# Self attention of a decoder layer: plain fp32 projections and scores in place of split halves, on eight cores

## What was changed

The fp32r halves go from the q, k, v projections and from the scores; what remains of them is in the output projection. Rotary takes its bias and its products straight from PSUM, one q and one k group at a time, and a head is stored as 64 rows (two heads to a tile), so that two heads are scored in the two halves of TensorE's rows. The output projection of batch 0 is made in the first steps of batch 1. q, k, x and v each have a buffer for each batch; the scores use three banks instead of two. The load of cross attention's weights comes after all moves.

```diff
-SEQ = [4 * g + j for j in range(NJ) for g in range(GROUPS)]
+SEQ = list(range(H))
...
-    wqk_hi = early("wqk_hi", [P, KT, 2048], f32r)
-    wqk_lo = early("wqk_lo", [P, KT, 2048], f32r)
+    wqk = early("wqk", [P, KT, 2048])
...
-    q_stack = sb("q_stack", [P, NJ, GROUPS, T], f32r)
-    k_cross = sb("k_cross", [P, NJ, GROUPS, T], f32r)
-    k_padded = sb("k_padded", [P, NJ, GROUPS, T], f32r)
-    v_tok = sb("v_tok", [P, TT, H * HD])
+    xt = [sb(f"xt{b}", [P, KT, T]) for b in range(B)]
+    kq = [sb(f"kq{b}", [P, H // 2, 2, T]) for b in range(B)]
+    v_tok = [sb(f"v_tok{b}", [P, TT, H * HD]) for b in range(B)]
...
+    ring, s_banks = [core.pair[0], core.out], [core.score[0], core.pair[1], core.score[1]]
...
+    XT_STEP, QK_STEP, V_STEP = 1, 2, 10
+
+    LATE = {0: (0, 1), 1: (2, 3), 2: (4, 5), 3: (6,), V_LAG: (7,)}
...
+    def move(queue, b, g, js):
+
+        for j in js:
+            for half in range(2):
+                at = 64 * (j % 2) + 32 * half
+                queue.dma_start(kq[b][at:at + 32, 2 * g + j // 2, :, :],
+                                rotated[32 * j:32 * j + 32, g % 2, half, :, :]).then_inc(moved[g].sem, 16)
...
         def rotate(b, n):
 
-            u = group(n)
-
-            dve.wait_ge(qk_biased_done.sem, qk_biased_done.after(b, n + 1))
-            if n >= 2:
+            dve.wait_ge(qk_ready.sem, qk_ready.after(b, n + 1))
+            if 8 * b + n >= 2:
                 dve.wait_ge(rotated_done.sem, rotated_done.after(b, n - 1))
-            s = n % 2
-            nc.vector.tensor_tensor(rot_b[:, s, :, :], qk_biased[:, s, ::-1, :], tables[:, 1:3, :], ALU.mult)
-            if n >= 3:
-
-                dve.wait_ge(half_lo_done.sem, half_lo_done.after(b, n - 2))
-            nc.vector.tensor_tensor(rotated[:, n % 3, :, :], qk_biased[:, s, :, :],
-                                    tables[:, 0:1, :].to_broadcast([P, 2, T]),
-                                    ALU.mult).then_inc(products_done.sem, 1)
+            s, bank, table = n % 2, projection_bank(b, 1 + n), tables[:, 1 - n % 2, :, :]
+            for half in range(2):
+                at = 8 * (1 - n % 2) + 2 * (n // 2) + half
+                part, bias = bank[:, T * half:T * half + T], bias_qk[:, at:at + 1]
+                nc.vector.scalar_tensor_tensor(straight[:, s, half, :], part, bias, table[:, 0, :],
+                                               ALU.add, ALU.mult)
+                last = nc.vector.scalar_tensor_tensor(crossed[:, s, 1 - half, :], part, bias, table[:, 2 - half, :],
+                                                      ALU.add, ALU.mult)
+            last.then_inc(products_done.sem, 1)
...
             for half in range(2):
-                at = slice(P * (2 * u + half), P * (2 * u + half) + P)
+                at = slice(P * (2 * n + half), P * (2 * n + half) + P)
                 for k in range(KT):
-                    last = three(pj[n % 2][:, T * half:T * half + T],
-                                 (wqk_hi[:, k, at], wqk_lo[:, k, at]),
-                                 (xt_hi[:, k, :], xt_lo[:, k, :]), k == 0, k == KT - 1)
+                    last = mm(bank[:, T * half:T * half + T], wqk[:, k, at], xt[b][:, k, :],
+                              start=(k == 0), stop=(k == KT - 1))
             last.then_inc(qk_ready.sem, 1)
...
             for k in range(KT):
-                last = three((pj[c % 2] if b else first_v_banks[c])[:, :], (xt_hi[:, k, tok], xt_lo[:, k, tok]),
-                             (wv_hi[:, k, at], wv_lo[:, k, at]), k == 0, k == KT - 1)
+                last = mm(projection_bank(b, 9 + c)[:, :], xt[b][:, k, tok], wv[:, k, at],
+                          start=(k == 0), stop=(k == KT - 1))
...
+        def scores_of_two(b, h):
+
+            if h % 4 == 0:
+                pe.wait_ge(*group_moved(b, h // 4))
+            if 16 * b + h >= 3:
                 pe.wait_ge(exp_done.sem, exp_done.after(b, h - 1))
+            elif h == 2:
+                pe.wait_ge(exp_done.sem, exp_done.after(b, 1))
+            two = [(slice(64 * (n % 2), 64 * (n % 2) + 64), s_bank(b, n)) for n in (h, h + 1)]
             for q, keys, at in ((0, P, 0), (1, 2 * P, P)):
                 tok = slice(P * q, P * q + P)
...
+                for r, bank in two:
+                    mm(bank[:, at:at + keys], kq[b][r, h // 2, 1, tok], kq[b][r, h // 2, 0, 0:keys],
+                       start=(q == 0), stop=False)
+            for r, bank in two:
+                mm(bank[:, 0:TRI].rearrange("p (n k) -> p n k", k=P)[:, 0:3:2, :], ident_b[:, :],
+                   mask_b[:, :].unsqueeze(1).to_broadcast([P, 2, P]), start=False,
+                   stop=True).then_inc(s_ready.sem, 1)
...
-            if live and (t > 0 or not first) and t < 15:
-                scores(b, t + 1, first)
+            if live and t % 2 and t < 15:
+                scores_of_two(b, t + 1)
             if more and t == 15:
-                scores(b + 1, 0, False)
+                scores_of_two(b + 1, 0)
...
+            if more and 0 <= t - QK_STEP < 8:
+                project_qk(b + 1, t - QK_STEP)
+            if more and 0 <= t - V_STEP < 4:
+                project_v(b + 1, t - V_STEP)
+            if live and not first:
+                for c in LATE.get(t, ()):
+                    output(b - 1, c)
...
         def start():
             keep_busy(2)
             transpose_xn(0)
-            keep_busy(6)
-            for n in range(8):
-                if n in (0, 2):
-
-                    for part in (n, n + 1):
-                        pe.wait_ge(*weights.lo_done[part])
-                project_qk(0, n, False)
+            keep_busy(4)
+            for n in range(6):
+                project_qk(0, n)
             pe.wait_ge(bf16_made, 2)
+            scores_of_two(0, 0)
+            for n in range(6, 8):
+                project_qk(0, n)
             project_v(0, 0)
-            keep_busy(5)
-            scores(0, 0, True)
-            scores(0, 1, True)
             project_v(0, 1)
...
         def load_weights():
-            sp.wait_ge(before.qk_ready.sem, before.qk_ready.after(B, 0))
+            wait_for_weights_memory(sp)
             weights.load(sp, 0)
...
-            first_moves()
-            for b in range(1, B):
-                next_moves(b, range(3))
-                if b == LAST:
-                    load_cross_weights()
-                next_moves(b, range(3, NJ))
+            for b in range(B):
+                for g in range(GROUPS):
+                    moves(b, g)
+            load_cross_weights()
```

More of the change, by code:

```diff
@@ L156, in self_attention @@
     sem, count = core.sem, core.count
-    wqk_hi = early("wqk_hi", [P, KT, 2048], f32r)
-    wqk_lo = early("wqk_lo", [P, KT, 2048], f32r)
-    wv_hi = early("wv_hi", [P, KT, 1024], f32r)
-    wv_lo = early("wv_lo", [P, KT, 1024], f32r)
-    tables = early("tables", [P, 3, T])
+    wqk = early("wqk", [P, KT, 2048])
+    wv = early("wv", [P, KT, 1024])
+    tables = early("tables", [P, 2, 3, T])
     bias_qk = early("bias_qk", [P, 16])
[L165 to L168, removed]
+    straight = early("straight", [P, 2, 2, T])
+    crossed = early("crossed", [P, 2, 2, T])
+    rotated = early("rotated", [P, 2, 2, 2, T])
     stage = sb("stage", [P, 1024])
@@ L231, in self_attention @@
     xt_ready = count("xt_ready", 1)
-    xt_hi_done = count("xt_hi_done", 1)
-    xt_lo_done = count("xt_lo_done", 1)
+    xt_done = count("xt_done", 1)
     qk_ready = count("qk_ready", 8)
-    qk_biased_done = count("qk_biased_done", 8)
     products_done = count("products_done", 8)
     rotated_done = count("rotated_done", 8)
[L238 to L242, removed]
+    moved = [count(f"moved{g}", 128) for g in range(GROUPS)]
     v_ready = count("v_ready", 4)
@@ L260, in self_attention @@
     out_done = count("out_done", 1)
-    DIRECT = 1
-    DIRECT_PRODUCTS = [(q_part, k_part, half) for q_part, k_part in ((0, 0), (0, 1), (1, 0)) for half in range(2)]
     T_LAG, C_LAG, V_LAG = 3, 4, 5
[L269 to L279, removed]
+    WO_HI, WO_LO = 0, 1
+    XT_STEP, QK_STEP, V_STEP = 1, 2, 10
+    LATE = {0: (0, 1), 1: (2, 3), 2: (4, 5), 3: (6,), V_LAG: (7,)}
     DRAIN = V_LAG + 2
-    def moved(moves, b, j):
-        return moves[j].sem, moves[j].after(b - 1 if j < DIRECT else b, moves[j].per)
     def copied_by_scalar(h):
-        return ROPE <= (h + C_LAG) % 16 < ROPE + 11
+        return QK_STEP <= (h + C_LAG) % 16 < QK_STEP + 11
     def copies(b, h):
@@ L308, in load_constants, with load_qk @@
         def load_constants():
+            qk_rows = w_qk.rearrange("(k p) n -> p k n", p=P)
+            v_rows = w_v.rearrange("(k p) n -> p k n", p=P)
+            def load_qk(g):
+                for n in (2 * g, 2 * g + 1):
+                    at = 1024 * (1 - n % 2) + 256 * g
+                    sp.dma_start(wqk[:, :, 256 * n:256 * n + 256],
+                                 qk_rows[:, :, at:at + 256]).then_inc(wqk_loaded[n], 16)
             load_x0(0)
-            weights.load(sp, 0)
```

(112 more changed lines are left out.)

241 lines of the change are left out of this document (85 added, 156 removed).

## The computation

```python
proj = layernorm(x) @ W_in.T + b_in               # q, k, v: 16 heads of 64 each
q, k, v = split(proj)
def _rope(x, sin, cos):
    x_hi, x_lo = x[..., :32], x[..., 32:]
    return concatenate([x_lo * cos + x_hi * sin, x_hi * cos - x_lo * sin], -1)
att = softmax(causal(rope(q) @ rope(k).T / 8))
x = x + (att @ v) @ W_out.T + b_out               # W_out: 256 x 1024
```

## Baseline

| | |
|---|---|
| time, 3 runs | 258.63 us median (258.08 to 264.55) |
| span of the profiled core (core 3) | 257.4 us |
| spans of the 8 cores | 251.3 to 257.4 us |
| granted TensorE clock, mean of a core | 0.926 to 0.946 of full speed |

### Its profile

One profiled execution on the slowest core, in us unless ns is written; L12 is line 12 of the kernel. 1 busy time (PEld: TensorE's weight loads), 2 busy tenths in 40 slices (PEclk: granted clock), 3 DMA queues, 4 the chain that ended last, 5 costly groups with the idle time before them and its releaser, 6 DMA issues. The chain is left out here.

```text
span 257.4 us, 4729 instructions; the slowest of 8 cores (251.3 to 257.4 us)
## 1 busy us (share of the span) xinstructions
PE 206.0 (80%) x1572; PEld 171.9 (67%) x1572; DVE 195.4 (76%) x390; ACT 151.6 (59%) x445; POOL 137.0 (53%) x212
## 2 busy tenths in 40 slices
PE   0648769999988899458998998979874979969193
PEld 0648758799777688256977886767753657858072
DVE  2538999959999883067576778865797489899976
ACT  1456541959687654096785687997867575445000
POOL 7007645348778662175553476868796544215331
PEclk9995997979999999958999999999999599999959
DMA  6994004679003579599000005600000000000002
GB/s 140 271 281 145 3 0 92 144 170 209 4 1 85 129 165 206 151 286 189 4 0 1 3 0 133 199 3 0 1 4 0 3 0 0 0 3 0 0 3 82
DMA packets 11495, 20.00 MB, mean 78 GB/s; under 512 B 2704, under 2 KB 7568, under 8 KB 11472
## 3 DMA queue, kind: packets, MB, share of 16 engines
q1 hardware_dynamic: 11472, 19.70, 30.4%
HBM read 10.00 MB, written 0.52 MB: 41 GB/s over the span
## 5 line engine op out<-in xcount | busy, mean ns | idle before, releaser
L1035 POOL TENSOR_SCALAR x_prob<-x_prob,x_rden 128x256 f32<-128x256 f32 x64 | 30.1, 482 | 19.8 <-DVE x_rden L1223 19.8
L408 POOL TENSOR_SCALAR s_prob<-s_prob,s_rden 128x128 f32<-128x128 f32 x32 | 18.2, 570 | 25.1 <-DVE s_rden L619 25.0
L400 POOL TENSOR_TENSOR s_rotated<-s_rotated,s_rot_b 128x512 f32<-128x512 f32 x16 | 22.9, 1429 | 15.8 <-DVE s_halves L595 8.3
L749 PE MATMUL score<-s_k_cross,s_q_stack 128*128 128x128 f32 (+1 forms) x56 | 18.9, 340 | 10.8 <-ACT s_prob L497 10.7
L675 PE MATMUL pair<-s_xt_hi,s_wqk_hi 128*128 128x256 f32 x64 | 20.6, 322 | 6.3 <-ACT s_qk_biased L458 5.1
L1131 ACT ACTIVATE x_prob<-score,x_nmax 128x256 f32<-128x256 f32 x42 | 19.9, 488 | 8.2 <-DVE x_nmax L1218 7.9
L1359 PE MATMUL turned<-ident,x_prob 128*128 128x128 f32 x128 | 21.0, 290 | 1.5 <-ACT x_prob_t L1124 0.8
L610 DVE TENSOR_REDUCE s_nmax<-score 128x3 f32<-128x384 f32 x32 | 17.5, 548 | 5.6 <-PE score L754 5.6
L749 PEld LDWEIGHTS score<-s_k_cross,s_q_stack 128*128 128x128 f32 x56 | 11.7, 208 | 13.4 <-ACT s_prob L497 13.1
L676 PE MATMUL pair<-s_xt_lo,s_wqk_hi 128*128 128x256 f32 x64 | 19.3, 302 | 0.0
L495 ACT ACTIVATE s_prob<-score,s_nmax 128x128 f32<-128x128 f32 x32 | 12.1, 379 | 12.0 <-DVE s_nmax L614 12.0
(11 more groups left out here) (233 smaller groups left out, 743.2 us busy)
## 6 DMA issues: line engine op xcount, KB each, us to landing
s_k_cross<-s_halves SPq DMA_DIRECT2D x28, 128.0 KB, 2.4
s_q_stack<-s_halves SPq DMA_DIRECT2D x28, 128.0 KB, 2.5
f_w_in<-f_w SPq DMA_DIRECT2D x2, 1024.0 KB, 9.5
s_k_padded<-s_halves SPq DMA_DIRECT2D x14, 128.0 KB, 2.4
s_v_tok<-a_w_v SPq DMA_DIRECT2D x2, 512.0 KB, 13.4
x<-x SPq DMA_DIRECT2D x2, 256.0 KB, 8.3
x<-a_w_qk SPq DMA_DIRECT2D x1, 512.0 KB, 5.7
s_stage<-a_w_qk SPq DMA_DIRECT2D x1, 512.0 KB, 7.4
```

The lines of the kernel that those rows point to most:

```text
L400: nc.gpsimd.tensor_tensor(rotated[:, n % 3, :, :], rotated[:, n % 3, :, :], rot_b[:, n % 2, :, :], ALU.add).then_inc(rotated_done.sem, 1)
L408: nc.gpsimd.tensor_scalar(pr[:, 0:P], pr[:, 0:P], rden[:, h % 4, 0:1], 1.0, ALU.mult, ALU.mult)
L749: mm(out[:, at:at + keys], q_stack[:, j, g, tok], k_cross[:, j, g, 0:keys], start=True, stop=False)
L1035: last = nc.gpsimd.tensor_scalar(pr, pr, rden[:, h % 4, q:q + 1], 1.0, ALU.mult, ALU.mult)
```

## Measured

Run time went down by 4.7%.

The changed kernel took 250.47 us (median of 6 runs, 243.26 to 256.44) beside 258.65 us (median of 6) for the kernel before. In three of its runs, the profiled one among them, cores of one die had a lower clock and took longer; without those the ratio is 0.9528, 95% interval 0.9463 to 0.9594, which is 12.2 us less (10.5 to 13.9), or about 246.4 us. Forecast were 21 us less and a range of 226 to 250 us: the time lies in the range, and the gain is little over half of the forecast one.

A forecast was written before the change was run, and what follows sets the result against it. VectorE was taken to set the pace first, with TensorE the next limit in batch 0's heads and a weight wait in batch 1; 12 + 3 + 6 = 21 us off 258.6 gave 237.5 us, range 226 to 250.

The forecast's parts named there:

- the three terms: Stretch up to the first head 12 us less, batch 0's heads 3 us less, batch 1 6 us less.
- The start: 12 us forecast: Stretch up to the first head: cheaper rotary work and no weight and activation splits, 12 us less.
- 5 us for the splits: Ahead of the first groups: four 1.2 us subtractions, each waiting for its cast, go; about 5 us less.
- 7 us for the rotary work of eight groups: VectorE before the first head: 1.9 us a group instead of 2.74, about 7 us less over eight groups.
- Batch 0: 3 us less forecast: Batch 0's heads: TensorE is the limit that then shows, so 3 us of VectorE's 7 us saving are kept.
- VectorE's 7 us: Batch 0's heads: 0.84 us less VectorE work on each of eight steps, 7 us.
- Plain fp32's price: TensorE's projection groups: four plain products at 405 ns, 1.6 us a group, about what it was.
- Batch 1: 6 us less forecast: Batch 1: ScalarE's 8.3 us wait for a cross attention weight nearly goes; after about 2 us taken back, 6 us less.
- The output pieces of batch 0: Landing in batch 1, they were to take back about 2 us of the gain there.
- two reasons: Batch 1's moves: one fp32 copy instead of many halves, and finished before the cross attention weight's load.
- The other side: Plain fp32 products do not overlap, TensorE's clock falls to 0.74: each batch grows 10 us, about 260 us; slower: chance 0.06.

## Review

### Why the prediction came out too low

The forecast was 237.5 us, 21 us less, with a range of 226 to 250; measured were 12.2 us less (10.5 to 13.9), about 246.4 us. The direction was right, and time was won at the start and in batch 1, as forecast. But none of the three terms had its size: the start gave less, batch 0 had the wrong sign, batch 1 gave more. That the total still fell into the range owes something to luck, since these errors partly cancel.

In what follows a group is 256 rows of q and k, which are projected and rotated together, and a maximum is VectorE's first operation on the scores of a head.

**The main cause of what was measured.** Three gains and one loss make it up. First, the start: no weight has to be split and the bias and the products are read straight out of PSUM, and the first head's maximum comes 7.5 us earlier on cores 0 to 3, 5.1 us by the median of all cores. This is read from the traces; no run took the parts of it apart. Second, cross attention's first weight is loaded at 85 us instead of 103, and ScalarE's wait for it in batch 1 is gone: 5.6 us. That was tried alone: with the load held back in the changed kernel until heads 4 and 5 of batch 1 are scored, the time rose by 5.4 us, give or take 2.8 (ratio 0.974 instead of 0.953). Third, the stretch behind that wait is 3.8 us shorter, for a reason that stays open. Against these stands batch 0, which became 2.6 us longer. That plain fp32 in itself gains was not shown: a projection group takes 1.73 us on TensorE instead of 1.43.

**The start: 12 us forecast, 5.1 to 7.5 measured.** The forecast added 5 us for the splits and 7 us for the rotary work of eight groups. Of the first part 3.3 us came (5.4 on core 3): the first rotary product starts at 14.0 us instead of 17.3, medians of eight cores. The second hardly did: from there to the first maximum it took 22.1 us instead of 23.6 (21.6 on core 3). The cost of the operations was sized well (1.57 us a group; 1.9 were forecast). What failed is the step that VectorE's saving per group reaches the first head. It left out two new dependences: TensorE's first scores now stand between group 6 and group 7, and they wait for moves between partitions that come behind 1 MB of other loads; GpSimd's sums wait for the same moves. TensorE stood 3.2 us (5.0 on core 0), and after that its clock was at 1.2 GHz for about 5 us, in which group 7 took 3.4 us instead of 1.7. With those loads behind the first moves, the first maximum came at 30.5 us, 5.8 us earlier on cores 0 to 3, with the clock at full throughout: most of what was missing.

**Batch 0: 3 us less forecast, 2.6 more measured.** The forecast took TensorE as the limit that shows once VectorE is relieved, and kept 3 of VectorE's 7 us. The limit was neither engine but the order on VectorE: the products of the group just made stand ahead of a maximum whose scores have long been ready, so that scores, group, products, maximum and exponentials follow one another in a ring of 7.4 us for two heads. Scoring two heads at once probably makes it longer, since both wait for the same exponentials; no run separates that. With the products one step later, and not one TensorE product less, batch 0 took 46.4 us instead of 51.9, 3 us under the kernel before (49.3), and the whole came to a ratio of 0.935 (0.924 to 0.946). The 3 us that were forecast are there, behind that one step.

**Plain fp32's price: nearly the right number from a wrong reading.** The forecast took a 405 ns record for a product and had 1.6 us a group. A plain product is two records (64 products left 128 of them); they start 0.21 us apart, so a product of 256 columns takes 0.43 us and a group 1.73 us. That 405 ns, the mean length of one record, lies so near is luck. The Trainium skill, "FP8 and Floating Point Precision", section "TensorE Precision Notes", gives true fp32 four passes through the array; 4 x 256 columns at 2.4 GHz are 0.427 us, an estimate from that page, and the trace agrees.

**Batch 1: 6 us less forecast, 9.4 measured.** The wait itself was sized well: 8.3 us on one core, less 2 us for other work, gave 6 us; 5.6 were measured over four cores. Two things were wrong around it. The output pieces of batch 0 were to take back 2 us; heads 0 to 4, where they lie, took 9.9 us as before (10.0). And heads 5 to 15 together with the way to cross attention gained 3.8 us that weren't forecast. In the kernel before, the clock was at 0.50 from 112 to 116 us on core 3, behind the long wait, but that isn't the main cause: with the weight's load late in the changed kernel, the clock fell in the same way, and heads 5 to 15 took 21.7 to 22.7 us on seven of eight cores, as against 22.1 in the changed kernel and 25.0 before. What in the new form of the scores or in the moved output pieces gives these 3 us was not isolated.

**Why the wait went.** The forecast had two reasons, fewer moves and moves that end before the load. An early load alone isn't enough: in the kernel before, with the same number of moves, loading the weights 16 us earlier gained nothing (ratio 1.003), as the moves came later, TensorE stood 5.9 us ahead of the scores that need them, and the step from head 3 to head 4 took 10.8 us instead of 4.0. An early start of the moves alone isn't either: in the changed kernel with each move of batch 1 made twice, 64 issues at 0.62 us ran to 96 us, and a wait of 0.8 to 4.2 us was back on every core. Fewer moves with a late start were not tried.

**The other side** (no two row groups at once, clock at 0.74, about 260 us) didn't come about. The scores of the two heads start within 0.04 us of each other, and both products of both heads end 0.93 us after the first one's start. The Trainium skill, "TensorEngine Tiling (Array Packing)", section "The Solution", describes such row tiles as independent; the trace agrees. From 45 to 84 us the clock on core 3 was 1.00.

### What to carry to other kernels

When work is taken off the busiest engine, follow the next chain through the order of instructions on each engine, and look for a short operation that is ready and stands behind long ones that aren't needed yet: moving the rotary products one step bought 5.5 us in batch 0, which with the cheaper products alone had become 2.6 us longer. When data now has to pass through a DMA before the first use, look at what is in the queues ahead of it; 1 MB that nobody needed for 25 us cost a stall and the clock. And a wait for a load at the end of a long row of issues needn't go away with a new order: here the earlier load moved the wait to the scores, and it took fewer issues as well.

### What the runs showed of the hardware that wasn't expected

**A tiny VectorE operation waits for GpSimd.** The minimum of 128x2 elements that follows each head's maximum takes 0.16 us, and 0.86 us in the steps with rotary work, where it ends as GpSimd's sum of 128x512 ends. Core 3 of the changed kernel, GpSimd and then VectorE:

```profile
47.85 1.27 POOL L353 TENSOR_TENSOR s_rotated<-s_straight,s_crossed 128x512 f32<-128x512 f32 x1 [3.00 <-DVE s_crossed L481]
```

```profile
48.27 0.87 DVE L500 TENSOR_TENSOR s_nmax<-s_nmax 128x2 f32<-128x2 f32 x1
```

Both end at 49.1 us; the same at 52.4 us. The maximum out of PSUM, which runs beside the same sum, keeps its 0.55 us. The Trainium skill, "SBUF — State Buffer", section "Who interferes with whom", says that a VectorE instruction with two SBUF inputs contends with a GpSimd instruction that reads SBUF, and calls the ports they share an exclusive lock; the trace agrees. It costs 0.7 us in the ring of batch 0, for a result of two columns.

**A pause costs twice.** After TensorE had stood for 3.2 us on core 3 and 5.0 us on core 0, its granted clock was at 0.50 to 0.66 in the stretches that follow, that is at 1.2 GHz for most of them, though it had enough to do. Core 0 of the changed kernel (window, its length, then busy us and counts of PE, PEld, DVE, ACT and POOL, the clock, DMA share, GB/s):

```profile
22.00:26.00 4.00, 0.68 (x4) 0.25 (x2) 2.40 (x7) 0.00 (x0) 2.71 (x3) 0.98 0.59 145
26.00:30.00 4.00, 2.34 (x11) 1.65 (x12) 0.82 (x3) 0.00 (x0) 2.34 (x2) 0.50 0.48 113
30.00:34.00 4.00, 4.00 (x14) 3.23 (x13) 0.92 (x3) 0.00 (x0) 0.15 (x1) 0.66 0.38 91
```

**The same wait decides how the slowest core ends.** Core 0 and core 3 have cross attention's first maximum at 127.1 and 126.9 us, and spans of 236.0 and 241.5 us. They part at 220 us in the feed forward, where GpSimd multiplies 128x1792 elements in 4.1 to 4.2 us. On core 0 it starts at 219.78 us, after VectorE's last multiply-add of 128x256 (L1623, two inputs in SBUF) has started, and none of core 0's takes more than 0.67 us. On core 3 it starts 0.2 us ahead of that last one, which then takes 4.19 us. Core 0, then core 3:

```profile
219.78 4.20 POOL L1477 TENSOR_TENSOR f_act_out<-f_act_out,f_row 128x1792 f32<-128x1792 f32 x1 [0.85 <-ACT f_row L1526]
```

```profile
220.11 4.13 POOL L1477 TENSOR_TENSOR f_act_out<-f_act_out,f_row 128x1792 f32<-128x1792 f32 x1
220.34 4.19 DVE L1623 SCALAR_TENSOR_TENSOR f_act_out<-f_h,f_taps,f_act_out 128x256 f32<-128x256 f32 x1
```

TensorE's waits for the result behind it, core 0, then core 3 (total, times, longest):

```profile
PE turned L1777 <- DVE f_top_part L1640: 3.3, 2, 1.9
```

```profile
PE turned L1777 <- DVE f_top_part L1640: 8.1, 2, 6.3
```

After the 6.3 us the clock on core 3 is at 0.50 from 228 to 234 us as well. In the two executions profiled the longest wait of a core is 1.9 or 6.3 us, nothing between: 6.3 on four of the eight cores of the changed kernel and on six of the kernel before. One such core is enough to set the time of the whole.

Beside a difference of that size between cores, a gain of 3 to 4 us in the middle, as with the first scores or the output projection's weights put later, shows in the starts of the maxima, while the intervals of the slowest core's time (0.941 to 0.957 and 0.935 to 0.957) still hold the 0.953 of the change.
